# Prefix tiles loaded in order, and other orders of the first and last steps, in a recurrent block with a feed-forward layer on eight cores

**Trace summary.** The page is one execution under the profiler, slowest core; times in us unless marked ns, Lnnn a source line. Parts: engine busy times, 40 slices in busy tenths (PEclk is TensorE's granted clock), DMA queues, the critical chain, the costliest instruction groups (busy, mean ns, idle before and its releaser), DMA issues.

```text
span 890.3 us, 15998 instructions; the slowest of 8 cores (886.7 to 890.3 us)
## 1 busy us (share of the span) xinstructions
PE 871.6 (98%) x5888; PEld 468.6 (53%) x5888; DVE 398.6 (45%) x747; ACT 319.4 (36%) x508; POOL 157.9 (18%) x157
## 2 busy tenths in 40 slices
PE   7899999999999999999999999999999999999997
PEld 3464565666666666666544444444444444444444
DVE  5753457777777777776610134001440014400144
ACT  4641154555544554444544201332114411133200
POOL 3551022333333333343320000000000000000000
PEclk9999999999999999999999999999999999999999
DMA  8989999654454444333589133101331013310132
GB/s 255 325 147 180 193 216 151 115 109 97 102 114 112 102 96 96 73 72 72 166 288 324 48 120 107 36 0 35 110 106 36 1 36 107 107 36 0 36 107 95
DMA packets 24988, 100.80 MB, mean 113 GB/s; under 512 B 2768, under 2 KB 3024, under 8 KB 20688
## 3 DMA queue, kind: packets, MB, share of 16 engines
q1 hardware_dynamic: 21600, 69.89, 24.6%
q0 software_dynamic: 3312, 29.89, 20.3%
HBM read 110.78 MB, written 31.46 MB: 160 GB/s over the span
## 4 chain that ended last, share of the span: by engine, by line
PE 88%; DMA 6%; POOL 2%; issue 1%; DVE 1%; SPq 1%; ACT 1%; DVEq 0%; POOLq 0%; ACTq 0%
PE ring L808 54%; PE psc L808 17%; PE pR L808 15%; DMA EB<-cxp 3%; DMA WW<-w1b 3%; PE ring L960 1%; POOL scA L317 1%; PE ring L883 1%; PE ring L1003 1%; SPq L249 0%; POOL rs L314 0%; POOL AB L375 0%; POOL biA L320 0%; SPq L252 0%; DVE EB L561 0%
## 5 line engine op out<-in xcount | busy, mean ns | idle before, releaser
L808 PE MATMUL ring<-xnT,WW 128*128 128x128 bf16 (+1 forms) x1792 | 229.0, 288 | 1.3 <-issue 0.8
L808 PEld LDWEIGHTS ring<-xnT,WW 128*128 128x128 bf16 x1792 | 133.6, 98 | 92.6 <-issue 1.9
L808 PE MATMUL ring<-WW,xnT 128*128 128x512 bf16 x768 | 176.4, 379 | 0.9 <-DVE AB L496 0.9
L619 DVE TENSOR_TENSOR EB<-psc,EB 128x512 f32<-128x512 f32 (+1 forms) x17 | 11.5, 676 | 278.6 <-PE psc L808 278.6
L706 ACT ACTIVATE CHB<-ring,CHB 128x512 bf16<-128x512 f32 x128 | 87.9, 687 | 128.5 <-PE ring L808 128.4
L808 PEld LDWEIGHTS ring<-WW,xnT 128*128 128x128 bf16 x768 | 73.0, 98 | 80.1 <-issue 1.5
L802 ACT ACTIVATE EB<-EB 128x512 f32<-128x512 f32 (+1 forms) x33 | 20.4, 619 | 203.6 <-DVE EB L619 203.6
L653 ACT ACTIVATE AB<-ring,CHB 128x128 bf16<-128x128 f32 x128 | 36.6, 368 | 79.8 <-PE ring L808 79.1
L808 PE MATMUL ring<-WW,EB 128*128 128x512 bf16 x272 | 61.5, 379 | 0.0
L808 PE MATMUL psc<-WW,CHB 128*128 128x512 bf16 (+1 forms) x272 | 59.8, 373 | 0.0
L808 PE MATMUL psc<-AB,CHB 128*128 128x512 bf16 (+1 forms) x272 | 59.8, 373 | 0.0
(11 more groups left out here) (148 smaller groups left out, 987.6 us busy)
## 6 DMA issues: line engine op xcount, KB each, us to landing
CHB<-xseg SPq DMA_DIRECT2D x16, 512.0 KB, 4.6
w2b<-w POOLq DMA_DIRECT2D x8, 1024.0 KB, 10.2
EB<-xseg SPq DMA_DIRECT2D x32, 256.0 KB, 3.6
EB<-s_scr SPq DMA_DIRECT2D x32, 256.0 KB, 3.9
out<-EB SPq DMA_DIRECT2D x31, 256.0 KB, 2.2
w1b<-w POOLq DMA_DIRECT2D x6, 1024.0 KB, 10.8
WW<-w1b SPq DMA_DIRECT2D x1, 6144.0 KB, 24.5
xnT<-cxp SPq DMA_DIRECT2D x4, 1024.0 KB, 32.3
```

The lines of the kernel that those rows point to most:

```text
L619: v.tensor_tensor(z, bank[4 + u % 4][:, 0:w], b2S[:, c0:c0 + w], ALU.add).then_inc(d_z, 1)
L808: return t.matmul(o, l, r, start=start, stop=stop, skip_group_check=True)
```

**Old kernel.**

| | before |
|---|---|
| time, median (3 runs) | 892.09 us (lowest 891.23) |
| profiled execution, its own time | 891.83 us |
| its span (slowest core; all cores 886.7 to 890.3) | 890.3 us |
| busy: PE / DVE / ACT / POOL | 871.6 / 398.6 / 319.4 / 157.9 us |
| mean granted TensorE clock, all cores | 0.996 to 1.000 |
| chain that ended last | PE 88%, DMA 6%, POOL 2% |

**Reference program.**

```python
xn = _layernorm(x)
Q, K, V = heads(xn @ Wq + bq), heads(xn @ Wk + bk), heads(xn @ Wv + bv)
scores = einsum('bhsd,bhtd->bhst', Q, K) / math.sqrt(64)
retained = einsum('bhst,bhtd->bhsd', scores * mask, V)   # mask[i, j] = 0.99**(i - j) for i >= j, else 0
normed = _layernorm(retained) * gamma + beta
s = normed * _sigmoid(xn @ Wg + bg) @ Wo + bo
g = _silu(_gelu(xn @ w1 + b1) @ w2 + b2)                 # w1: 1024 x 4096, w2: 4096 x 1024
x = x + s * g
```

**Patch.** SyncE's prefix loads, which were issued all at once, each wait for the tile three ahead (for a pair of tiles, a pair two ahead). The load of Wv is issued one tile earlier on GpSimd, with no wait for a prefix load; those of the K and V biases and of Wk after the prefix tiles. T' starts before the turned blocks of row 3, with the two banks of PSUM swapped and another order of its blocks for the first column block. The number of warm-up products goes from 20 to 30. In the loop, K is turned after Q's second half in step 1 as in the others, and on DVE some small steps of step 1 are done in step 2. The load of w1 is issued one step earlier.

```diff
@@ sp_prog
         for j in range(1, NSL):
+            if j >= 3:
+                e.wait_ge(l_xt1[j - 3], 16)
             e.dma_start(out=xpb[j // 2][:, 1024 * (j % 2):1024 * (j % 2) + 1024],
                         in_=xpre[:, 1024 * j:1024 * j + 1024]).then_inc(l_xt1[j], 16)
         for pr in range(NSL // 2, NPP):
+            if pr < NSL // 2 + 2:
+                e.wait_ge(l_xt1[2 * pr - 3], 16)
+            else:
+                e.wait_ge(l_xp[pr - 2 - NSL // 2], 16)
             e.dma_start(out=xpb[pr], in_=xpre[:, 2048 * pr:2048 * pr + 2048]
                         ).then_inc(l_xp[pr - NSL // 2], 16)
...
-            if i == NC:
+            if i == NC - 1:
                 e.wait_ge(p_q, 2 * NC)
                 e.wait_ge(l_w1c, 16 * 6)
                 e.dma_start(out=W3[:, :], in_=w1b[:, :]).then_inc(l_w1r, 16)
+            if i == NC:
                 e.wait_ge(p_g, 2 * NC)
@@ pool_prog
-            if j == NPT - 4:
-                e.wait_ge(l_xp[-2], 16)
+            if j == NPT - 5:
                 e.dma_start(out=W3[:, 0:8192], in_=Wv[:, :]).then_inc(l_wv, 16)
-            if j == NPT - 2:
+            if j == NPT:
                 e.dma_start(out=HB[:, 8192:10240], in_=bkv[:, :]).then_inc(l_bkv, 16)
                 e.dma_start(out=W3[:, 8192:16384], in_=Wk[:, :]).then_inc(l_wk, 16)
@@ dve_prog (the row-3 turn is read from bank[2], T' from [psc, pR] in place of [pR, psc])
+        def scales(i):
+            if i + 2 < NC:
+                r_scale(8)
+                x_scale(i + 2)
+            else:
+                r_scale(9)
         for i in range(1, NC + 1):
             a = i - 1
             if i < NC:
                 K(i)
             mask(a, 0)
+            if i == 2:
+                scales(1)
+                late(0)
             G(a, 0)
...
-            if a == 0:
+            if a in (0, NC - 2):
                 state(a)
-            if i + 2 < NC:
-                r_scale(8)
-                x_scale(i + 2)
-            else:
-                r_scale(9)
-            if 0 < a < NC - 1:
-                state(a)
-            late(a)
+            if a > 0:
+                scales(i)
+                if a < NC - 2:
+                    state(a)
+                late(a)
@@ act_prog, pe_prog (loop): KT(i) after Q(i, 1) and xT(i + 1) in every step
@@ pe_prog
-        for k in range(20):
+        for k in range(30):
             mm(bank[0], zz[:, 0:128], zz[:, :], True, True)
...
-        t.wait_ge(l_wv, 16)
-        t.wait_ge(d_pe, 5)
-        t.wait_ge(a_pe, 6)
-        turn(3, 4, 0)
...
             if n == 0:
-                t.wait_ge(d_pe, 6)
-                t.wait_ge(a_pe, 8)
+                t.wait_ge(l_wv, 16)
             if n == 1:
-                t.wait_ge(d_pe, 8)
+                t.wait_ge(d_pe, 7)
+                turn(3, 2, 0)
                 t.wait_ge(a_pe, 9)
             if n >= 2:
                 t.wait_ge(d_tp, n - 1)
-            for bt in range(NDM):
+            if n == 4:
+                t.wait_ge(d_pe, 8)
+            for bt in ((0, 1, 2, 4, 5, 6, 3, 7) if n == 0 else range(NDM)):
+                if n == 0 and bt == 3:
+                    t.wait_ge(a_pe, 6)
                 for ns in range(2):
-                    i = mm([pR, psc][n % 2][:, 512 * ns:512 * ns + 512],
+                    i = mm([psc, pR][n % 2][:, 512 * ns:512 * ns + 512],
                            MS(bt, 128 * at, 128), Wv_(bt, 512 * ns, 512),
```

More of the change, by code:

```diff
@@ L462, in dve_prog @@
         v.tensor_copy(MS3[:, 4:8, 384:512],
-                      bank[4].bitcast(BF16)[:, 0:512].rearrange("p (b n) -> p b n", n=128)
+                      bank[2].bitcast(BF16)[:, 0:512].rearrange("p (b n) -> p b n", n=128)
                       ).then_inc(d_pe, 1)
@@ L470, in dve_prog @@
             v.wait_ge(p_tp, n + 1)
-            v.scalar_tensor_tensor(TP[at], bvB, mcol[:, at:at + 1], [pR, psc][n % 2][:, :],
+            v.scalar_tensor_tensor(TP[at], bvB, mcol[:, at:at + 1], [psc, pR][n % 2][:, :],
                                    ALU.mult, ALU.add).then_inc(d_tp, 1)
@@ L765, in act_prog @@
                 xT(i + 1)
-                KT(i)
             Q(i, 1)
@@ L769, in act_prog @@
                 xT(i + 1)
+            KT(i)
             if o >= 0:
-                KT(i)
                 O(o, 0, slot(i, U_O0))
@@ L1065, in pe_prog @@
                 xT(i + 1)
-            if o >= 0:
-                KT(i)
+            KT(i)
             su(a)
```

**Predicted.** The prediction took TensorE to bound the kernel nearly everywhere, with most idle or slow time in the prefix. It summed 892.1 - 7.6 (first pass) - 0.7 (turned blocks) - 1.0 (loop, w1) = 882.8 us and predicted 882.5 us, 877.5 to 888.5.

**After the run.** The edit cost 0.75% of the run time.

The changed kernel took 898.42 us (six runs, 896.66 to 901.27) where the kernel before took 892.12 us in the same session: a ratio of 1.0075, with a 95% interval of 1.0053 to 1.0098. It is slower by 6.3 us, and the eight cores, which lay within 4 us of each other, have come apart. Medians here count all executions, of which a few ran in a slower state, with one die at a lower clock (two with the pacing undone, 974.5 and 1023.38 us; that kernel's median is 891.24 us without them), while ratios leave these out.

What follows compares the result with a forecast made beforehand.

Steps and rivals of the forecast that it cites:

- Paced, the first pass ends at 50 to 51.5 us.: Prefix: paced tiles land one by one, every 1.58 us from near 12 us, ending the first pass 7 to 8.3 us sooner.
- a tile every 2.1 us: Prefix, slower case: three tiles in flight leave DMA engines idle between waits; first pass ends at 61 us, about 894 us.
- just ahead of T': Load of Wv before T': issued near 40 us instead of 48.43, it would land by 58 us.
- The turned blocks: Start of T' after the second pass: not waiting for the turned blocks saves about 0.7 us.
- The loop, about 1 us: Loop: its other orders and the sooner w1 touch small gaps, about 1 us together.

**Why the prediction was wrong.**

The prediction gave 882.5 us (877.5 to 888.5); the kernel took 898.42. Two of its steps failed: it left out of the sum a load that the paced loads push back and that TensorE comes to wait for, and its largest term, 7.6 us from a sooner end of the first pass over the prefix tiles, did not come. As an estimate from these runs, the 15.9 us between the two numbers are some 6 us for the wait, some 8 for the first pass (7.6 us sooner was expected, 0.6 us later was measured with the pacing alone) and 1.7 for T' and the loop, whose gain the time does not show.

**The main cause.** The kernel lost 6.3 us because two parts of the change meet. Paced loads put the core's own first chunks behind the last prefix load in SyncE's queue (issued near 41 us instead of 18 us), and the load of the weights Wv, issued by GpSimd at 44.9 to 46.4 us, sooner than before and with no wait for the tiles, was under way at the same time. Chunk 1 then took 9.3 to 21.9 us to land, by core. DVE has that chunk's statistics ahead of the emptying of the first pass's banks, so TensorE stood idle for up to 8.9 us before its second pass over the tiles, and the clock fell to 0.50 meanwhile, so that the pass took 9.72 us for 8.00. With only these statistics moved behind the eviction the kernel took 892.59 us; with only Wv put back, 892.65 us; with only the pacing undone, 891.63 us. Each removes the wait, and each returns 5.8 to 6.8 us.

The prediction looked at where the prefix tiles land and where Wv lands, and never asked what else stands behind these loads in SyncE's queue, nor which engine waits for it in program order before it serves TensorE. That step failed: it was left out of the sum.

The Trainium skill, page "DMA: Bandwidth & Descriptors", section "Queues, rings and completion order", says that each DMA engine takes turns between the queues that have work for it. The traces fit that: chunk 1 came by SyncE's queue, Wv by GpSimd's, and beside Wv it took up to 21.9 us where it took 9.6 to 11.1 us with Wv issued after the last tile. They do not show the turns themselves, and turns alone do not say why chunk 1 took only 9.3 us on core 1 beside the same Wv.

**"Paced, the first pass ends at 50 to 51.5 us."** The prediction let each prefix tile land 1.58 us after the one before, as fast as TensorE takes them, and so put the end of the first pass 7.6 us sooner. This term was wrong by itself. With the pacing alone the second pass started at 58.2 us at the median of the cores, 0.6 us later than before (57.6), and the kernel took 893.09 us. The tiles come in order, but no faster: between 10 and 20 us the queues moved 265 to 290 GB/s for 309 to 320 before, and the DMA engines were busy for 0.90 to 0.97 of that stretch, 0.97 to 1.00 before. The last pair landed at 48 to 51 us, later than the 46.3 to 47.2 us of all loads at once, and not at the 40 us that 331 GB/s would give. After that landing come the statistics, the scales, ScalarE and TensorE of two tiles: on core 0 with the pacing alone DVE began the last pair at 48.18 us and the second pass started at 57.94, 9.8 us later. The sum took TensorE's throughput for the limit and left out the last landing and the chain behind it. What the prediction named as the way to a slower end, a tile every 2.1 us because the DMA engines idle between waits, was the right worry about the pacing, but not the main cause (and from a start at 12 us it would end the first pass at 62.4 us, not at the 61 given).

**Wv "just ahead of T'".** T', the product of the tiles' sum with Wv, follows the second pass. Wv was expected to go out near 40 us and went at 46.16 us on the slowest core, since GpSimd issues it after the scale of tile 19, which is no sooner than that; it took 19.4 us to land. It did arrive in time: no core waited for it at T' in the changed kernel. When it was moved behind the last tile, T' waited up to 5.8 us, so it has little room on either side.

**The turned blocks.** T' no longer waits for the blocks that are turned over the diagonal, for which 0.7 us were expected. This term held in the trace: on the cores without the wait T' starts 9.3 to 9.5 us after the second pass began, 10.3 us before.

**The loop, about 1 us.** The other orders in the loop's steps brought nothing that the time shows. With everything but the pacing the kernel took 891.63 us beside 891.49 before, though T' started some 2 us sooner. On half of the cores an idle gap of 2.3 us and more in step 2, for which the profile names no releaser (0.8 to 1.1 us on the cores that had one before), and a clock that fell with it (0.58 to 0.81 between 148 and 152 us) go with the loss of the gain; there the kernel took 833.2 to 833.5 us from the second pass to its end, on the cores with a short gap 829.7 to 830.7. The gap ends 0.8 to 1.6 us after a fetch of instructions has landed, as the last section shows.

**What to carry to other kernels.**

Before a queue is slowed or a load moved, list everything that stands behind it in the same queue, when it will now land, beside which other transfers, and which engine waits for it in program order ahead of work that the critical engine needs. The place of the wait can be cheaper to mend than the load: moving one tile's statistics behind an eviction returned 5.8 us here and no load had to move. With eight cores the slowest one counts, so a load that is late on a few cores sets the time, while what the quick cores gain does not show.

**What the runs showed of the hardware that was not expected.**

How far one 2 MB load (Wv) was issued behind another of 0.5 MB (chunk 1) made a large difference to the other: 4.1 to 4.6 us behind, chunk 1 took 9.3 to 21.9 us; with Wv put back, 5.6 to 6.8 us behind, it took 8.7 to 10.7 us on all cores. The time of Wv's issue by itself does not decide: at 46.16 us on core 0 of the changed kernel chunk 1 took 21.9 us, at 46.21 us on core 7 with Wv put back 9.7. Why two cores with the same distance of 4.1 us took 9.3 and 21.9 us is open.

TensorE's idle gap in step 2 stands after the 19th of 32 products in the kernels with 30 warm-up products and after the 28th in those with 20, with no releaser in the profile in either. Ten more products ahead move it by nine, and it comes after the same number of TensorE's instructions in both, 2236 (2222 on cores whose trace lacks some products): it is tied to a place in the instruction stream. It is there on 47 of the 56 cores of the seven kernels and lasted 0.3 to 2.9 us. The traces tie it to a late fetch of instructions: on each of the 47 cores TensorE goes on 0.8 to 1.6 us after the end of a 16 KB transfer of the kind "instruction", and on the nine others that transfer had ended 1.3 us or more ahead of this place. On core 1 with the pacing undone, where the gap ends at 149.33 us, it ran from 147.02 to 148.13 us; in the list of DMA queues from 135 to 155 us it is the only one of its queue (transfers, MB, share):

```profile
q8 instruction: 1, 0.02, 0.3%
```

No run moved or removed this fetch, and why it came late on some cores is open. The Trainium skill, page "Runtime: NRT & Kernel Launch", section "Instruction fetch mechanics", says that an engine's instructions are fetched in blocks by DMA while it runs, mostly hidden. By the traces this one was not hidden.

After gaps of 2.0 to 2.9 us in that place the clock fell on some cores and not on others: on core 5 of the kernel without pacing it stayed at 1.00 through a gap of 2.30 us, and on core 4 it fell to 0.71 after one of the same length; after 2.02 us it fell to 0.80 on core 2 of the changed kernel.
